# Cross-attention on one core: fills of the next batch's blocks three in a slot, and a new order of the first loads, splits and projections

### What does this kernel compute?

```python
Q, K, V = x @ w_q.T, ctx @ w_k.T, ctx @ w_v.T          # x (8, 1024, 512), ctx (8, 64, 512), split in 16 heads
attn = softmax(Q @ K.T / sqrt(32))
out = (attn @ V) @ w_o.T + b_o
h = out + x
return (h - mean(h)) * rsqrt(var(h) + 1e-5) * gamma + beta
```

### What does the change do?

The fills of batch b (from 1 on) go out three in each of the eight slots of batch b-1, behind that slot's other DMAs. Of the fills of batch 0, SyncE issues the low parts and ScalarE the high parts. The loads of the output weights, of gamma and beta and of the first residual rows move from the start into slots 0 to 4. VectorE splits the first four tiles of x, where GpSimd did, and GpSimd the value weights, where VectorE did; the 1.0 columns of `vbd_hi` are set by GpSimd. The second projection of values comes ahead of the slots.

```diff
@@ sync
+            for u in range(KT, SPLIT_AHEAD):
+                sp.wait_ge(x_lo_done, u - KT + 1)
+                load_xT(u)
             sp.dma_start(inverse[64:96, :], b_o.partition_broadcast(32)).then_inc(bias_loaded, 16)
-            for row, src in ((gamma_row, gamma), (beta_row, beta)):
-                sp.dma_start(row[:, :], src.partition_broadcast(P)).then_inc(gains_loaded, 16)
-            for k in range(KT):
-                load(wo_raw, k, woT_v, wo_loaded)
-            for s in range(2):
-                sp.dma_start(x_raw[:, s, :], x[s * P:(s + 1) * P, :]).then_inc(x_loaded[s], 16)
-            for u in range(KT, SPLIT_AHEAD):
-                sp.wait_ge(x_lo_done, u - KT + 1)
-                load_xT(u)
             sp.wait_ge(keys_zeroed, 2)
             sp.wait_ge(keys_lo_done, G)
-            fill_keys(0)
-            sp.wait_ge(bias_lo_done, 1)
-            sp.dma_start(max_rows[65:66, :].bitcast(fp32), inverse[65:66, :]).then_inc(bias_filled, 16)
-            sp.wait_ge(values_zeroed, 3)
+            for j in range(4):
+                fill_keys(sp, 0, 1, j)
+            sp.wait_ge(values_zeroed, 10)
             sp.wait_ge(values_lo_done, 1)
-            fill_values(0)
-            fill_keys(1)
-            fill_values(1)
-            for u in range(SPLIT_AHEAD, SPLIT_AHEAD + 3):
-                sp.wait_ge(x_lo_done, u - KT + 1)
-                load_xT(u)
+            for n in range(8):
+                fill_values(sp, 0, 1, n)
+            def late_loads(t):
+                if t == 0:
+                    sp.wait_ge(bias_lo_done, 1)
+                    sp.dma_start(max_rows[65:66, :].bitcast(fp32), inverse[65:66, :]).then_inc(bias_filled, 16)
+                    for u in range(SPLIT_AHEAD, SPLIT_AHEAD + 3):
+                        sp.wait_ge(x_lo_done, u - KT + 1)
+                        load_xT(u)
+                if t < KT:
+                    load(wo_raw, t, woT_v, wo_loaded)
...
+            def next_blocks(t):
+                b, r = t // PER_BATCH + 1, t % PER_BATCH
+                if b >= BATCHES:
+                    return
+                if r == 0:
+                    wait(sp, scores_done, t)
+                for f in range(3 * r, 3 * r + 3):
+                    if f == 8:
+                        wait(sp, c_product, PER_BATCH * (b - 1))
+                        sp.wait_ge(values_lo_done, b // 2 + 1)
+                    if f < 8:
+                        fill_keys(sp, b, f // 4, f % 4)
+                    else:
+                        fill_values(sp, b, (f - 8) // 8, (f - 8) % 8)
...
-                b = t // PER_BATCH + 1
-                if t % PER_BATCH == 0 and 2 <= b < BATCHES:
-                    sp.wait_ge(scores_done, t)
-                    fill_keys(b)
-                if t % PER_BATCH == 1 and 2 <= b < BATCHES:
-                    sp.wait_ge(c_product, t - 1)
-                    fill_values(b)
+                late_loads(t)
...
+                next_blocks(t)
@@ tensor
             project_values(0)
+            project_values(1)
...
                 if t == 0:
-                    project_values(1)
                     project_values(2)
@@ scalar
+            act.wait_ge(keys_zeroed, 2)
+            act.wait_ge(keys_hi_done, G)
+            for j in range(2):
+                fill_keys(act, 0, 0, j)
             queries_to_hi(0)
+            for j in range(2, 4):
+                fill_keys(act, 0, 0, j)
+            values_to_hi(0)
+            act.wait_ge(values_zeroed, 10)
+            act.wait_ge(values_hi_done, 1)
+            for n in range(4):
+                fill_values(act, 0, 0, n)
+            values_to_hi(1)
+            for n in range(4, 8):
+                fill_values(act, 0, 0, n)
             act.wait_ge(bias_loaded, 16)
             to_hi(max_rows[64:96, :], inverse[64:96, :]).then_inc(bias_hi_done, 1)
             for u in range(KT, SPLIT_AHEAD):
                 split_x(u)
-            values_to_hi(0)
@@ vector
-                split_lo(wv_raw, wv_hi, wv_lo, k, wv_hi_done, wv_lo_done)
...
+                dve.wait_ge(x_hi_done, k + 1)
+                to_lo(x_lo[:, 0, k, :], xT_raw[:, k, :], x_hi[:, 0, k, :]).then_inc(x_lo_done, 1)
@@ gpsimd
+            for k in range(KT):
+                pool.wait_ge(wv_hi_done, k + 1)
+                nc.gpsimd.tensor_tensor(wv_lo[:, k, :], wv_raw[:, k, :], wv_hi[:, k, :].bitcast(fp32), ALU.subtract
+                                        ).then_inc(wv_lo_done, 1)
...
-            for u in range(SPLIT_AHEAD):
+            for u in range(KT, SPLIT_AHEAD):
                 split_x(u)
```

More of the change, by code:

```diff
@@ L153, in value_blocks, with fill_keys, fill_values @@
             return t[first:first + 32, s, :, col:col + DK].bitcast(fp32)
+        def fill_keys(queue, b, part, j):
+            t, bd = ((keys_hi, kbd_hi), (keys_lo, kbd_lo))[part]
+            queue.dma_start(key_blocks(bd, b % 2, j),
+                            t[DK * j:DK * (j + 1), b, :, :].bitcast(fp32).rearrange("p g (k i) -> p (g k) i", k=2)
+                            ).then_inc(kbd_filled[b % 2], 16)
+        def fill_values(queue, b, part, n):
+            half, head, pair = n // 4, n // 2 % 2, n % 2
+            t, bd = ((values_hi, vbd_hi), (values_lo, vbd_lo))[part]
+            first = KEYS * (b % 2) + 32 * half
+            queue.dma_start(value_blocks(bd, b % 2, half, head, pair),
+                            t[first:first + 32, b // 2, :].bitcast(fp32).rearrange(
+                                "p (g q d) -> p g q d", q=4, d=DK)[:, :, 2 * pair + head, :]
+                            ).then_inc(vbd_filled[b % 2], 16)
         block = ctx.enter_context(nc.Block())
@@ L164, in load_xT @@
                              ).then_inc(xT_loaded[u % KT], 16)
[L166 to L184, removed]
             for k in range(KT):
@@ L203, in _ @@
                             signs[0:1, part, :].rearrange("p (k i) -> p k i", k=2)).then_inc(select_filled, 16)
-            sp.dma_start(inverse[64:96, :], b_o.partition_broadcast(32)).then_inc(bias_loaded, 16)
-            for row, src in ((gamma_row, gamma), (beta_row, beta)):
-                sp.dma_start(row[:, :], src.partition_broadcast(P)).then_inc(gains_loaded, 16)
-            for k in range(KT):
-                load(wo_raw, k, woT_v, wo_loaded)
-            for s in range(2):
-                sp.dma_start(x_raw[:, s, :], x[s * P:(s + 1) * P, :]).then_inc(x_loaded[s], 16)
             for u in range(KT, SPLIT_AHEAD):
@@ L213, in _ @@
                 load_xT(u)
+            sp.dma_start(inverse[64:96, :], b_o.partition_broadcast(32)).then_inc(bias_loaded, 16)
             sp.wait_ge(keys_zeroed, 2)
             sp.wait_ge(keys_lo_done, G)
-            fill_keys(0)
-            sp.wait_ge(bias_lo_done, 1)
-            sp.dma_start(max_rows[65:66, :].bitcast(fp32), inverse[65:66, :]).then_inc(bias_filled, 16)
-            sp.wait_ge(values_zeroed, 3)
+            for j in range(4):
+                fill_keys(sp, 0, 1, j)
+            sp.wait_ge(values_zeroed, 10)
@@ L220, in _ @@
             sp.wait_ge(values_lo_done, 1)
-            fill_values(0)
-            fill_keys(1)
-            fill_values(1)
-            for u in range(SPLIT_AHEAD, SPLIT_AHEAD + 3):
-                sp.wait_ge(x_lo_done, u - KT + 1)
-                load_xT(u)
+            for n in range(8):
[9 more added lines that the diff above has]
+                    load(wo_raw, t, woT_v, wo_loaded)
+                if t == 4:
+                    for row, src in ((gamma_row, gamma), (beta_row, beta)):
+                        sp.dma_start(row[:, :], src.partition_broadcast(P)).then_inc(gains_loaded, 16)
+                if t == 3:
+                    for s in range(2):
+                        sp.dma_start(x_raw[:, s, :], x[s * P:(s + 1) * P, :]).then_inc(x_loaded[s], 16)
@@ L228, in _ @@
             for t in range(SLOTS + OUT_LAG + 2):
                 if t < SLOTS:
-                    wait(sp, max_turned_done, t + 1)
+                    sp.wait_ge(max_turned_done, t + 1)
                     wait(sp, shifted_done, t)
@@ L477, in _ @@
                 if t == 0:
-                    values_to_hi(1)
                     values_to_hi(2)
@@ L534, in _ @@
                 dve.wait_ge(keys_hi_done, g + 1)
-                to_lo(keys_lo[:, :, g, :], ps_s[:, g, :].rearrange("p (b k) -> p b k", k=KEYS), keys_hi[:, :, g, :]).then_inc(keys_lo_done, 1)
+                to_lo(keys_lo[:, :, g, :], ps_s[:, g, :].rearrange("p (b k) -> p b k", k=KEYS), keys_hi[:, :, g, :]
+                      ).then_inc(keys_lo_done, 1)
             queries_to_lo(0)
+            values_to_lo(0)
+            values_to_lo(1)
             dve.wait_ge(bias_hi_done, 1)
             to_lo(inverse[64:96, :], inverse[64:96, :], max_rows[64:96, :]).then_inc(bias_lo_done, 1)
-            values_to_lo(0)
             def shift_of(t):
@@ L589, in _ @@
                 if t == 0:
-                    values_to_lo(1)
                     values_to_lo(2)
@@ L634, in _ @@
```

(15 more changed lines are left out.)

### What did one profiled run look like?

The page is one execution under the profiler, slowest core; times in us unless marked ns, Lnnn a source line. Parts: engine busy times, 40 slices in busy tenths (PEclk is TensorE's granted clock), DMA queues, the critical chain, the costliest instruction groups (busy, mean ns, idle before and its releaser), DMA issues.

```text
span 680.2 us, 8709 instructions
## 1 busy us (share of the span) xinstructions
PE 598.6 (88%) x2602; PEld 434.2 (64%) x2602; DVE 476.4 (70%) x872; ACT 443.5 (65%) x794; POOL 477.5 (70%) x326
## 2 busy tenths in 40 slices
PE   8461878979999799969999799969998999999875
PEld 7351656757777577747777577757775677777543
DVE  6622567857888588857887688857885788888545
ACT  7302687757777477757776677757775777777630
POOL 4200676858888588858887788858885888877660
PEclk9885999998999799989999799979999899999788
DMA  8512111232323423342223433233324332222322
GB/s 311 174 32 77 36 36 35 63 105 92 97 96 77 141 72 96 101 110 85 92 74 73 145 96 98 70 106 97 98 63 110 102 97 82 66 67 67 97 85 85
DMA packets 84223, 63.05 MB, mean 93 GB/s; under 512 B 56752, under 2 KB 56752, under 8 KB 84176
## 3 DMA queue, kind: packets, MB, share of 16 engines
q1 hardware_dynamic: 84176, 62.49, 30.8%
HBM read 39.39 MB, written 16.78 MB: 83 GB/s over the span
## 4 chain that ended last, share of the span: by engine, by line
PE 61%; SPq 22%; issue 4%; ACT 4%; DMA 4%; DVE 4%; POOL 1%; DVEq 0%
PE ps_q L267 21%; PE ps_o L267 20%; SPq L181 12%; PE ps_c L267 10%; PE ps_s L321 6%; SPq L170 4%; PE ps_s L331 4%; DMA max_rows<-max_turned 3%; SPq L234 2%; ACT probs L450 2%; SPq L163 1%; ACT inverse L457 1%; DMA wv_raw<-in_wvT 1%; SPq L249 1%; SPq L160 1%
## 5 line engine op out<-in xcount | busy, mean ns | idle before, releaser
L649 POOL TENSOR_TENSOR p_lo<-probs,p_hi 128x1024 fp32r<-128x1024 f32 x64 | 153.7, 2401 | 51.8 <-ACT p_hi L396 51.8
L657 POOL TENSOR_TENSOR y<-y,gamma_row 128x512 f32<-128x512 f32 x60 | 77.5, 1292 | 68.1 <-ACT y L487 67.9
L639 POOL TENSOR_TENSOR x_lo<-xT_raw,x_hi 128x512 fp32r<-128x512 f32 x64 | 82.9, 1298 | 51.0 <-ACT x_hi L396 51.0
L267 PE MATMUL ps_q<-x_hi,wq_lo 128*128 128x512 f32 x256 | 113.8, 445 | 0.0
L556 DVE STREAM_TRANSPOSE turned<-ps_s 128x1024 f32<-128x1024 f32 x64 | 79.8, 1247 | 46.1 <-PE ps_s L321 46.1
L267 PE MATMUL ps_o<-wo_hi,c_lo 128*128 128x512 f32 x256 | 103.8, 406 | 2.2 <-POOL c_lo L664 2.2
L267 PE MATMUL ps_q<-x_lo,wq_hi 128*128 128x512 f32 x256 | 105.7, 413 | 0.0
L267 PE MATMUL ps_q<-x_hi,wq_hi 128*128 128x512 f32 x256 | 105.3, 411 | 0.0
L267 PE MATMUL ps_o<-wo_hi,c_hi 128*128 128x512 f32 x256 | 102.4, 400 | 0.0
L267 PE MATMUL ps_o<-wo_lo,c_hi 128*128 128x512 f32 x256 | 102.3, 400 | 0.0
L444 ACT ACTIVATE inverse<-ps_c 64x512 f32<-64x512 f32 x64 | 38.1, 595 | 82.2 <-PE ps_c L267 82.0
(11 more groups left out here) (91 smaller groups left out, 1164.8 us busy)
## 6 DMA issues: line engine op xcount, KB each, us to landing
xT_raw<-in_xT SPq DMA_DIRECT2D x64, 256.0 KB, 3.1
x_raw<-in_x SPq DMA_DIRECT2D x64, 256.0 KB, 2.8
out<-y SPq DMA_DIRECT2D x64, 256.0 KB, 2.2
max_rows<-max_turned SPq DMA_DIRECT2D x128, 16.0 KB
ctx_raw<-in_ctxT SPq DMA_DIRECT2D x4, 256.0 KB, 3.9
wk_raw<-in_wkT SPq DMA_DIRECT2D x4, 256.0 KB, 4.5
wq_raw<-in_wqT SPq DMA_DIRECT2D x4, 256.0 KB, 5.5
wv_raw<-in_wvT SPq DMA_DIRECT2D x4, 256.0 KB, 6.7
```

The costliest lines, as they stand in the source:

```text
L267: mm = nc.tensor.matmul(dst, lhs, rhs, start=(first and n == 0), stop=(last and n == len(passes) - 1))
L639: nc.gpsimd.tensor_tensor(x_lo[:, c % 2, k, :], xT_raw[:, k, :], x_hi[:, c % 2, k, :].bitcast(fp32), ALU.subtract).then_inc(x_lo_done, 1)
L649: nc.gpsimd.tensor_tensor(p_lo[:, :, :], probs[:, :, :], p_hi[:, :, :].bitcast(fp32), ALU.subtract).then_inc(p_lo_done, 1)
L657: nc.gpsimd.tensor_tensor(y[:, s, :], y[:, s, :], gamma_row[:, :], ALU.mult).then_inc(scaled_done, 1)
```

### What were the times without the change?

| | before |
|---|---|
| median of 3 runs | 682.78 us (680.63 to 684.13) |
| profiled execution | 681.96 us, span 680.2 us |
| PE busy | 598.6 us (88%) |
| POOL busy | 477.5 us (70%) |
| DVE busy | 476.4 us (70%) |
| ACT busy | 443.5 us (65%) |
| chain that ended last | PE 61%, SPq 22%, issue 4%, ACT 4%, DMA 4%, DVE 4% |
| of it, value fills (L181) and key fills (L170) | 12% and 4% |

### What was predicted before the run?

TensorE was taken to set the pace in steady slots, but to idle behind SyncE's fill bursts and at the start. 682.8 less 41 us (steady) and 28 us (start) gave 614 us, range 605 to 630.

### What happened to the run time?

The kernel now needs 10.0% less time.

| | before | after |
|---|---|---|
| median | 683.45 us (680.63 to 686.85) | 615.54 us (614.22 to 615.91) |
| profiled execution's span | 680.2 us | 614.1 us |
| PE busy | 598.6 us (88%) | 585.9 us (95%) |
| mean granted clock of TensorE, of 1 | 0.937 | 0.981 |
| chain that ended last: PE, SPq | 61%, 22% | 91%, under 0.5% |

Ratio after to before: 0.9001, 95% interval 0.8957 to 0.9045. The kernel is faster by 68 us.

A forecast was written before the change was run, and what follows sets the result against it.

The forecast's parts named there:

- The steady part: Steady slots, batch to batch: SyncE's fill bursts cost 6.8 us for each of six batches; 41 us should go whole.
- both bursts cost: Once per batch SyncE issues 8 key fills, then 16 value fills, 0.6 us each; the maxima's copies wait behind them.
- three fills fit into SyncE's wait of 3.5 us a slot: Each slot: three fills add 1.9 us to SyncE, which waits 3.5 us for each turned maximum, so should fit.
- The strongest way to be wrong: Every slot: three fills delay the maxima, 106 us more against 69 less, about 720 us; slower given 0.02.
- The start, said to give 28 us: Before the slots: fewer fills on SyncE, first maxima sent at 33 instead of 61.18 us, 28 us off.
- The first slots, said to stay: Slots right after the start: bound by their own chain, so no change.
- Giving half of batch 0's fills to ScalarE: Start: 12 fills go to ScalarE; its 7 us of issues stand ahead of its part of the first maximum.

### Why the prediction came out right, and where one of its terms was off

The main cause of the gain is the time for which SyncE's instruction stream was taken up by issuing fills, 0.60 to 0.65 us each, while the copies of the row maxima waited behind them. It accounts for the 42 us in the steady slots and for the larger part of the 26 us at the start, of which a run by itself shows 10. There the fills also began 5.3 us earlier, mainly by the new order on VectorE. The forecast was 614 us, and 615.54 us was measured. The steady part came out as forecast; that the start came within some 2 us is in part luck, as something the forecast left out made up for a part of its error.

- **The steady slots, said to give 41 us for six batches.** Measured: with the fills of batches 2 to 7 spread three to a slot and nothing else changed, the kernel took 641.45 us against 683.64, 42 us less. In the kernel before, eight slots took 75.03 us, and in the changed one each slot is 8.53 us, 68.2 for eight. Of the 6.8 us lost to each batch, 1.8 were the clock: after the 4.90 us of idling TensorE was granted the half clock of 1.2 GHz, and the next twelve query matmuls took 4.40 us instead of 2.99 and the subtraction 0.79 instead of 0.43. The page "TensorE: Matmul & The Clock Gate" of the Trainium skill, section "HAM oscillation — how this bites in real kernels", describes such a kernel, in which each wait for a DMA is followed by matmuls at half clock. By the rows just named this trace agrees.
- **That both bursts cost, 8 key fills and 16 value fills.** Nearly all of it was the second. The maxima behind the value fills went out 5.4 to 6.2 us late in each of the six batches. Those behind the key fills went out within 0.04 us in three batches and 0.5 to 1.0 us late in the other three, and TensorE waited 0.23 us for the latest of them. The sum did not suffer, since it was taken from the period of a whole batch.
- **That three fills fit into SyncE's wait of 3.5 us a slot.** They fit, and six do as well: with six a slot in half of the slots the time was 614.64 us, and 1.8 us of room was left in such a slot. Eight are the limit: with two copies of maxima (1.3 us) and three other DMAs (1.5 us) they fill a slot of 8.53 us to within 0.4 us, and in three batches they overran it. The 3.5 us understated the room, because SyncE had a second wait in the same slot, for TensorE's subtraction (115.2 us over 51 slots in the kernel before, 19.1 us over 10 after the change).
- **The strongest way to be wrong, three fills delaying the maxima in every slot, by issue or in the shared DMA queue, about 720 us.** Neither happened. With three fills in each slot all maxima of the changed kernel went out within 0.04 us of being ready. With a quarter of the packets in each fill of batches 2 to 7, in the old bursts, the time stayed at 682.49 us (ratio 0.9992, 0.9974 to 1.001), so what these fills put into the queue delayed nothing that counted. The page "DMA: Bandwidth & Descriptors" of the Trainium skill, section "Issuing engines are not separate DMA queues", says that issuing from several engines saves the sequencer's issue time only, and that this is usually small beside the transfer. The first half agrees: with ScalarE issuing twelve of the first fills SyncE was free at 31.4 instead of 37.1 us, and the time was the same. The second does not hold here: a value fill took 0.60 us to issue and 1.8 us from issue to landing, and 16 issues in a row took 11 us, where a slot has 8.5.
- **The start, said to give 28 us, with the first maxima sent at 33 us.** This is the term that was off. The forecast took the kernel before as sending them at 61.18 us. That is when SyncE began to issue the second of the two copies; it began the first at 60.45. In the changed kernel these two times are 36.39 and 35.66 us, so the maxima were sent 24.8 us earlier and not 28. The first steps were right: the keys' low parts ended at 21.2 us (forecast 21) and their fills at 24.1 (forecast 24). The maxima themselves were late. The forecast had put ScalarE's twelve issues only ahead of ScalarE's own small part of the maximum. But VectorE's stream waited too, ahead of its maxima, for the bias's high part, which ScalarE makes behind those issues, so the whole chain of 3.7 us on VectorE ran after them. With the bias's high part made ahead of the value fills and nothing else changed, VectorE started at 28.30 instead of 31.91 us, and the kernel took 610.76 us.
- **What the forecast left out at the start.** The second copy of the first maxima landed 2.13 us after its issue began, where it had taken 3.73, so the first subtraction came 26.4 us earlier (38.66 instead of 65.04 us). The first slots, said to stay, took 0.8 us more. TensorE's steady pace was reached 25.6 us earlier, at 80.88 instead of 106.46 us. The faster landing thus made up for a part of the maxima's lateness, by luck.
- **What of the start's gain comes from what.** With the fills of batch 1 alone put back ahead of the slots the kernel took 625.65 us, 10 us more. Giving half of batch 0's fills to ScalarE, which the forecast counted in, was worth nothing by itself: with all of them on SyncE the kernel took 616.0 us, as then the maxima were ready at 32.3 us but waited for SyncE until 37.1. The rest has no run of its own, but it can be read from SyncE's stream, which alone set the first maxima both in that last kernel and in the kernel before. Between these two the first subtraction came 25.0 us earlier (40.08 instead of 65.04 us). Of this the fills of batch 1, gone from the stream, are 16 us; with ScalarE helping, only 10 of them counted, as the maxima were then the later of the two. The fills began 5.3 us earlier, mainly because the split of the value weights and the 1.0 columns, 7 us of VectorE's stream, no longer stood ahead of the keys' low parts. A copy of the bias and three loads of x, 2.3 us, went out behind the maxima, and the faster landing gave 1.6 us. The loads of the output weights, of gamma and beta and of the residual rows, which also moved, gave nothing on this path: in the kernel before SyncE was done with them and waited 4.5 us for the keys ahead of its first fill.

The sum: 42 us in the steady slots and 26 us at the start make 68 us, as measured.

### What carries over to other kernels?

A queue of DMA issues is an engine with a cost per instruction. Where a small copy on the critical path shares it with background copies, count issues against the length of a slot: what fits was free here, and what overran stopped TensorE and then cost its clock too. So spread such background copies over all slots that can hold them, and put them behind the copy that someone waits for. When issues move to a second engine, follow what that engine's own stream holds back, because a small operation behind them can stop a third engine.

### What did the runs show of the hardware?

- The issue of a fill took about the same whatever it carried: eight value fills took 5.03 us with 4 KB each and 5.17 us with 16 KB each, while a 256 KB load in a quiet slot took 0.43 to 0.45 us to issue. Cutting packets did not help. That fewer and larger fills would help was not tried.
- A quarter of the packets also left the landing of a value fill at 1.8 us, as before.
- The second copy of the first maxima took 3.73 us from issue to landing where three 256 KB loads had been issued right ahead of the copies (3.47 us in the kernel with the old start and the fills spread), and 2.12 us where 16 value fills of 16 KB had. No run changed that alone.
- An idle stretch of TensorE can cost more than itself: letting the first maxima go 3.6 us earlier gave 4.8 us, as the granted clock in 40 to 50 us stayed at 1.00 instead of falling to 0.76.
